# Turned row maxima in another PSUM bank, VectorE's order in attention, one maximum operation per unit, a narrower mask product

### What is the reference?

```python
def _L0_attn_ref(x, Wqkv, bqkv, Wo, bo):
    kqv = (x @ Wqkv + bqkv).reshape(b, s, 3, NUM_HEADS, HEAD_SIZE)
    q, k, v = kqv[:, :, 0], kqv[:, :, 1], kqv[:, :, 2]
    scores = jnp.einsum('bsnh,btnh->bnst', k, q) / math.sqrt(HEAD_SIZE)
    scores = jnp.triu(scores) + -10000.0 * jnp.tril(ones, k=-1)
    attn = jax.nn.softmax(scores, axis=2)
    out = jnp.einsum('bnkq,bknh->bqnh', attn, v)
    return out.reshape(b, s, NUM_HEADS * HEAD_SIZE) @ Wo + bo
...
x = x + 0.5 * _L0_ffn_ref(_layernorm(x), ...)
x = x + _L0_attn_ref(_layernorm(x), Wqkv, bqkv, Wo, bo)
x = x + 0.5 * _L0_ffn_ref(_layernorm(x), ...)
```

### Which lines change?

`m_turn` writes columns 256 to 383 of bank 7 instead of columns 0 to 127 of bank 6, and waits for bank 7's earlier users (`done` or `ot_in`) instead of the a side's; the first half of the a side no longer waits for ScalarE's copy of the maxima, and `weigh` now does. On VectorE `residual` moves ahead of the first two maxima of a step, and `row_stats` from the step's end to behind `divide`. Units 2 and 3 take one maximum operation over four blocks of 128 instead of two over 384 and 128 columns, and `join_blocks` reduces the three values of a row to one. The second pair of mask matmuls of a unit covers 64 columns of a block instead of 128, with a mask made for that.

```diff
@@ -204,12 +204,12 @@
 
 
         pass_bf = sb("pass_bf", [P, 2 * P], BF16, a_ctx)
-        fall_bf = sb("fall_bf", [P, 2 * P], BF16, a_ctx)
+        fall_bf = sb("fall_bf", [P, P], BF16, a_ctx)
         hiT = sb("hiT", [P, 2, S], F32R, a_ctx)
         loT = sb("loT", [P, 2, S], F32R, a_ctx)
         qst = [sb(f"qst{n}", [P, 4, S], F32R, a_ctx) for n in range(3)]
         kst = [sb(f"kst{n}", [P, 4, S], F32R, a_ctx) for n in range(3)]
-        smax = [sb(f"smax{n}", [P, 2, 2, TB], F32, a_ctx) for n in range(2)]
+        smax = [sb(f"smax{n}", [P, 2, 2, 3 + TB], F32, a_ctx) for n in range(2)]
         m_neg = sb("m_neg", [P, 2, 16], F32R, a_ctx)
         mT = [sb(f"mT{n}", [32, P], F32R, a_ctx) for n in range(2)]
         v = [sb(f"v{n}", [P, TB, H, 32], F32, a_ctx) for n in range(2)]
@@ -538,7 +538,7 @@
                 act.wait_ge(s["mt_ps"], g + 1)
                 if g >= 2:
                     act.wait_ge(s["m_in"][g % 2], 64 * (g // 2))
-                nc.scalar.activation(mT[g % 2][:], banks[0:32, 6, 0:P], ACT.Copy).then_inc(s["mt_sb"], 1)
+                nc.scalar.activation(mT[g % 2][:], banks[0:32, 7, D:D + P], ACT.Copy).then_inc(s["mt_sb"], 1)
 
             def exponentials(g, u):
                 act.wait_ge(s["s2"], ROW_UNITS * g + u + 1)
@@ -698,8 +698,6 @@
                         pe.wait_ge(s["v_sb"], 2 * ((step + 3) // 4) + 1)
                     else:
                         pe.wait_ge(s["lo"], 2 * ((step + 4) // 2) + 1)
-                elif 0 <= step + 1 < NG:
-                    pe.wait_ge(s["mt_sb"], step + 2)
                 elif step > STEPS[0]:
                     a_side_left(step - 1)
 
@@ -748,11 +746,11 @@
             def m_turn(g):
 
                 pe.wait_ge(s["m_hi"], 2 * g + 2)
-                last = min(g - 2, NG - 6)
-                a_side_left(last)
-                if last < g - 2:
-                    pe.wait_ge(s["mt_sb"], g)
-                pe.matmul(banks[0:32, 6, 0:P], m_neg[:].rearrange("p a b -> p (a b)"), id_r[:],
+                if g >= 6:
+                    pe.wait_ge(s["done"], g - 5)
+                elif g >= 3:
+                    pe.wait_ge(s["ot_in"], g - 2)
+                pe.matmul(banks[0:32, 7, D:D + P], m_neg[:].rearrange("p a b -> p (a b)"), id_r[:],
                           start=True, stop=True).then_inc(s["mt_ps"], 1)
 
             def pair_free(kind, g, u):
@@ -782,14 +780,16 @@
                 for half in range(2):
                     for odd in range(2):
                         rows = slice(64 * odd, 64 * odd + 64)
-                        w = slice(half * P, half * P + P)
+                        keys = slice(64 * half, P)
+                        fall = fall_bf[rows, 0:P - 64 * half]
                         if u < 2:
-                            dst, fall = o[:, odd, 3 * P:4 * P], fall_bf[rows, w]
+                            dst = o[:, odd, 3 * P + 64 * half:4 * P]
                         else:
                             blocks = o[:, odd, :].rearrange("p (c q) -> p c q", q=P)
-                            dst = blocks[:, 2:4, :] if u < 4 else blocks[:, 1:4:2, :]
-                            fall = fall_bf[rows, w].unsqueeze(1).to_broadcast([64, 2, P])
-                        mm = pe.matmul(dst, pass_bf[rows, w], fall, start=False, stop=True, skip_group_check=True)
+                            dst = blocks[:, 2:4, keys] if u < 4 else blocks[:, 1:4:2, keys]
+                            fall = fall.unsqueeze(1).to_broadcast([64, 2, P - 64 * half])
+                        mm = pe.matmul(dst, pass_bf[rows, half * P:half * P + P], fall, start=False, stop=True,
+                                       skip_group_check=True)
                 mm.then_inc(s["s1"], 1)
 
             def scores(g, u):
@@ -812,6 +812,7 @@
             def weigh(g):
 
                 pe.wait_ge(s["causal"], 8 * (g + 1))
+                pe.wait_ge(s["mt_sb"], min(g + 3, NG))
                 if g % 4 == 0:
                     pe.wait_ge(s["v_sb"], 2 * (g // 4) + 2)
                 if g >= 4:
@@ -1099,24 +1100,31 @@
                     dve.wait_ge(s["m_hi"], 2 * g - 2)
                 o, m = pair_of("bound", g, u), smax[g % 2]
                 if u < 2:
-                    nc.vector.tensor_reduce(m[:, :, u, 3], o, X, ALU.max).then_inc(s["mx"], 1)
+                    dst = m[:, :, u, 6]
                 elif u < 4:
-                    nc.vector.tensor_reduce(m[:, :, u - 2, 2], o[:, :, 0:3 * P], X, ALU.max)
-                    nc.vector.tensor_reduce(m[:, :, u - 2, 0], o[:, :, 3 * P:4 * P], X, ALU.max).then_inc(s["mx"], 1)
+                    dst, o = m[:, :, u - 2, 0:4], o.rearrange("p o (c k) -> p o c k", k=P)
                 else:
-                    nc.vector.tensor_reduce(m[:, :, :, 1], o.rearrange("p o (a k) -> p o a k", a=2), X, ALU.max)\
-                        .then_inc(s["mx"], 1)
+                    dst, o = m[:, :, :, 4], o.rearrange("p o (a k) -> p o a k", a=2)
+                nc.vector.tensor_reduce(dst, o, X, ALU.max).then_inc(s["mx"], 1)
+
+            def join_blocks(g):
+
+                dve.wait_ge(s["mx"], ROW_UNITS * g + 4)
+                m = smax[g % 2]
+                nc.vector.tensor_reduce(m[:, :, :, 5], m[:, :, :, 0:3], X, ALU.max).then_inc(s["joined"], 1)
 
             def put_maxima(g):
 
                 dve.wait_ge(s["mx"], ROW_UNITS * (g + 1))
                 if g >= 1:
                     dve.wait_ge(s["mt_ps"], g)
-                m = smax[g % 2][:].rearrange("p o a j -> p (o a j)")
-                nc.vector.tensor_scalar(m_neg[:, 0, :], m, -1.0, None, ALU.mult).then_inc(s["m_hi"], 1)
+                dve.wait_ge(s["joined"], g + 1)
+                m = smax[g % 2][:].rearrange("p o a j -> p (o a) j")[:, :, 3:3 + TB]
+                hi, lo = (m_neg[:, n, :].rearrange("p (r j) -> p r j", j=TB) for n in range(2))
+                nc.vector.tensor_scalar(hi, m, -1.0, None, ALU.mult).then_inc(s["m_hi"], 1)
                 dve.wait_ge(s["m_hi"], 2 * g + 1)
-                nc.vector.scalar_tensor_tensor(m_neg[:, 1, :], m, -1.0, m_neg[:, 0, :].bitcast(F32),
-                                               ALU.mult, ALU.subtract).then_inc(s["m_hi"], 1)
+                nc.vector.scalar_tensor_tensor(lo, m, -1.0, hi.bitcast(F32), ALU.mult, ALU.subtract)\
+                    .then_inc(s["m_hi"], 1)
 
             def divide(i):
                 dve.wait_ge(s["o_ps"], i + 1)
@@ -1153,14 +1161,14 @@
                 normalise(i)
             dve.wait_ge(bias_in, 64)
             nc.vector.tensor_copy(pass_bf[:], oT[0][:, 0, 0:2 * P]).then_inc(s["masks"], 1)
-            nc.vector.tensor_copy(fall_bf[:], oT[0][:, 0, 2 * P:4 * P]).then_inc(s["masks"], 1)
+            nc.vector.tensor_copy(fall_bf[:], oT[0][:, 0, 2 * P:3 * P]).then_inc(s["masks"], 1)
             combine(FS[0], TB, TB + 2, True)
             for step in STEPS:
+                if 0 <= step - 5 < NT:
+                    residual(step - 5)
                 if 0 <= step + 2 < NG:
                     maximum(step + 2, 0)
                     maximum(step + 2, 1)
-                if 0 <= step - 5 < NT:
-                    residual(step - 5)
                 if step == -4:
                     combine(FS[0], TB + 2, 2 * TB, True)
                 a_side(step, 0)
@@ -1168,6 +1176,8 @@
                     maximum(step + 2, 2)
                 if 0 <= step - 4 < NT:
                     divide(step - 4)
+                if 0 <= step - 6 < NT:
+                    row_stats(step - 6)
                 if step == -4:
                     combine(FS[0], 2 * TB, 2 * TB + 2, True)
                 a_side(step, 1)
@@ -1180,10 +1190,9 @@
                 if 0 <= step - 4 < NT:
                     o_lo(step - 4)
                 if 0 <= step + 2 < NG:
+                    join_blocks(step + 2)
                     maximum(step + 2, 4)
                     put_maxima(step + 2)
-                if 0 <= step - 6 < NT:
-                    row_stats(step - 6)
                 if step == NG + 3:
                     norm_factors(FS[1], 0, NT - 2, 1)
             residual(NT - 1)
@@ -1479,9 +1488,10 @@
 def mask_factors():
 
     r = np.arange(P)
-    last = np.concatenate([64 * half + r[:, None] % 64 + np.zeros((1, P)) for half in range(2)], axis=1)
-    at = np.tile(r, 2)[None, :]
-    return np.concatenate([at <= last, np.where(at > last, -BIG, 0.0)], axis=1).astype(np.float32)
+    query = r[:, None] % 64
+    rows = np.concatenate([r[None, :] == query + 64 * half for half in range(2)], axis=1)
+    fall = np.where(r[None, :] > query, -BIG, 0.0)
+    return np.concatenate([rows, fall, np.zeros((P, P))], axis=1).astype(np.float32)
 
 
 def rows_by_chunk(w):
```

(2 more changed lines are left out.)

### What did one profiled run look like?

How to read it: one execution, slowest core, us unless ns; L and a number is a source line. 1 busy time by engine, 2 the same in 40 slices (tenths; PEclk the granted TensorE clock), 3 DMA queues, 4 the chain that set the end, 5 groups by cost and what they waited for, 6 DMA issues and landing times.

```text
span 698.1 us, 11324 instructions
## 1 busy us (share of the span) xinstructions
PE 536.8 (77%) x3970; PEld 435.9 (62%) x3970; DVE 414.5 (59%) x854; ACT 261.5 (37%) x416; POOL 234.8 (34%) x318
## 2 busy tenths in 40 slices
PE   1889959999804568979988988775598994999940
PEld 0589859999802446545655655443377984999940
DVE  5577745555646775466677656523648662565537
ACT  2743423333401024455465354451454541333310
POOL 0226742444421313233333223230014770344430
PEclk9999998999955675898999999886599995999985
DMA  6673866666171675174165270000203555344229
GB/s 217 189 224 119 253 143 175 205 200 208 62 254 59 77 92 78 22 88 73 22 93 70 27 93 2 3 1 0 71 1 95 171 175 111 107 126 127 90 92 330
DMA packets 63678, 79.26 MB, mean 114 GB/s; under 512 B 16396, under 2 KB 50124, under 8 KB 63628
## 3 DMA queue, kind: packets, MB, share of 16 engines
q1 hardware_dynamic: 56812, 59.89, 38.2%
q0 software_dynamic: 6816, 18.69, 7.4%
HBM read 34.27 MB, written 31.34 MB: 94 GB/s over the span
## 4 chain that ended last, share of the span: by engine, by line
PE 37%; DVE 13%; issue 6%; POOL 5%; ACT 4%; DMA 4%; SPq 2%; DVEq 0%; POOLq 0%; ACTq 0%
PE banks L317 7%; PE banks L826 7%; PE banks L319 6%; PE banks L318 6%; POOL sorted_x L499 4%; PE banks L808 3%; DVE x L1230 2%; PE banks L1004 1%; PE banks L779 1%; DVE x L1236 1%; DVE smax L1107 1%; ACT prob L549 1%; PE banks L1022 1%; PE banks L837 1%; DMA kst<-hiT 1%
## 5 line engine op out<-in xcount | busy, mean ns | idle before, releaser
L506 POOL DMA_INDIRECT token_y<-ys,goal x78 | 74.8, 958 | 120.5 <-DVE ys L1417 108.9
L549 ACT ACTIVATE prob<-banks 128x1024 f32<-128x1024 f32 x80 | 80.3, 1027 | 34.7 <-PE banks L808 34.2
L499 POOL DMA_INDIRECT sorted_x<-xn,slot x64 | 65.6, 1026 | 26.1 <-issue 18.9
L317 PE MATMUL banks<-eh,exh 128*128 x156 | 55.5, 356 | 0.0
L826 PE MATMUL banks<-prob,v 128*32 128x128 f32 (+3 forms) x512 | 47.3, 520 | 9.6 <-DVE x L1136 9.5
L1104 DVE TENSOR_REDUCE smax<-banks 128x2 f32<-128x768 f32 x32 | 30.6, 955 | 39.4 <-PE banks L792 39.3
L450 POOL TENSOR_SCALAR_AFFINE_SELECT prob<-prob 128x256 f32<-128x256 f32 x96 | 36.8, 407 | 49.7 <-ACT prob L549 49.7
L318 PE MATMUL banks<-el,exh 128*128 x156 | 52.1, 334 | 0.0
L319 PE MATMUL banks<-eh,exl 128*128 x156 | 52.0, 334 | 0.0
L808 PE MATMUL banks<-qst,kst 50*128 50x512 f32 (+3 forms) x256 | 41.2, 382 | 10.0 <-DVE smax L1105 8.3
L317 PE MATMUL banks<-eh,ehh 128*128 x156 | 44.2, 283 | 4.3 <-DVE ehl L1410 4.3
(11 more groups left out here) (176 smaller groups left out, 1454.3 us busy)
## 6 DMA issues: line engine op xcount, KB each, us to landing
stage<-sorted_x SPq DMA_DIRECT2D x40, 256.0 KB, 3.0
stage<-w_exp SPq DMA_DIRECT2D x16, 608.0 KB, 4.8
sorted_x<-blank SPq DMA_DIRECT2D x1, 5160.0 KB, 22.3
sorted_x<-blank SPq DMA_DIRECT2D x4, 1290.0 KB, 7.6
prob<-token_y SPq DMA_DIRECT2D x8, 512.0 KB, 7.4
qst<-hiT SPq DMA_DIRECT2D x32, 128.0 KB, 4.1
kst<-hiT SPq DMA_DIRECT2D x32, 128.0 KB, 5.4
eh<-token_y SPq DMA_DIRECT2D x8, 512.0 KB, 7.4
```

The costliest lines, as they stand in the source:

```text
L317: pe.matmul(out_ap, xhi, whi, start=first, stop=False)
L499: pool.indirect_dma_start(out=sorted_x[f], out_offset=bass.IndirectOffsetOnAxis(ap=slot[:, i:i + 1], axis=0), in_=xn[:, i, :], in_offset=N ...
L506: pool.indirect_dma_start(out=token_y, out_offset=bass.IndirectOffsetOnAxis(ap=goal[:, 2 * p + c:2 * p + c + 1], axis=0), in_=ys[p % 2][:, ...
L549: nc.scalar.activation(prob_all[:, (ROW_UNITS * g + u) % NPR, :, :], pair_of("score", g, u), ACT.Exp, scale=HD ** -0.5).then_inc(s["p"], 1)
```

### How fast was the old version?

| what | before |
|---|---|
| median of 3 runs | 696.92 us |
| the profiled execution: its own time, its span | 699.92 us, 698.1 us |
| PE busy over the span | 536.8 us (77%) |
| VectorE (DVE) busy | 414.5 us (59%) |
| ScalarE (ACT) busy | 261.5 us (37%) |
| mean granted TensorE clock, share of full | 0.872 |
| 14 us of attention, 370 to 384 us: PE, DVE, ACT busy | 11.99, 10.17, 7.91 us |
| 14 us of attention, 410 to 424 us: PE, DVE, ACT busy | 10.75, 8.70, 6.69 us |

### Did it help?

Run time went down by 3.4%.

The changed kernel takes 674.44 us (median of 4 runs, 668.96 to 678.98) against 698.09 us for the kernel before in the same comparison; the ratio is 0.9659 with a 95% interval of 0.958 to 0.9738. In later rounds on another occasion it took 673.63 us against 695.4 us, ratio 0.9684 (0.9645 to 0.9723). The change gains 22 to 24 us; 10 us was forecast.

The account below looks back on a forecast made before the run. The prediction took TensorE to bound the kernel in attention; gains of 6, 5, 1.5 and 2 us sum to 14.5 us, less 4 us for new waits, giving 686.5 us, range 678.5 to 694.

Parts of the forecast that it names:

- The direction forecast: Whole kernel: faster by over 0.5% with chance 0.82, within 0.5% 0.12, slower by over 0.5% 0.06.
- 6 us for the a side: Attention, a side's first half: with the maxima in bank 7 it no longer waits for ScalarE's copy; 6 us gained.
- 5 us for the product with v: Attention: with the residual first, its 9.5 us wait goes; last steps wait about 0.7 us for the copy; 5 us gained.
- 1.5 us for score units: Score units' waits for the second maximum: one operation replaces two, 0.16 us less per unit; 1.5 us gained.
- 4 us taken off for new waits: Attention: a faster TensorE meets busy VectorE sooner, so more waits for maxima appear; 4 us off the gain.
- a smaller mask product: Mask product on the chain: a quarter of its columns go, about 0.2 us a step; 2 us gained.
- the shared queue of maxima, residual and product with v: Output-side bank: if TensorE waits 0.6 us more per step than it gains in 16 steps, about 706 us.
- Mask and maximum: Score units and mask products: 1.5 us from the single maximum operation and 2 us from the narrower mask.

### Why was the prediction too small?

The main cause of the outcome is the residual's place ahead of the maxima together with the other bank for the turned maxima. With these two alone the kernel took 675.02 us, ratio 0.9715 (0.9671 to 0.9759) to the kernel before; the whole change had 0.9684 in the same rounds. Both take idle time from TensorE, and a large part of what they gain is a granted clock that falls less often: between the second and the last copy of the maxima TensorE's busy time went from 160.2 us in the kernel before to 146.6 us with these two alone, for as many matmuls, and its idle time from 26.5 to 16.4 us. The direction forecast was right; the size was not: 686.5 us, 10.4 us below the 696.92 us that stood then, is less than half of the gain, and the measured 674.44 us lies below the range of 678.5 to 694 us.

*The step that failed: waits were priced at their own length.* The prediction summed idle microseconds (6 us for the a side, 5 us for the product with v, 1.5 us for score units, 4 us taken off for new waits), and had no term for the clock. For the whole change idle time fell by 8.2 us, near the 8.5 us of that sum; busy time fell by 12.9 us, where the forecast had 2 us for a smaller mask product. In each of the three late steps of attention (410 to 450 us before, with no projection work to fill TensorE) the kernel before waited 2.3 to 2.6 us for the residual, 7.2 us together; behind each wait the granted clock fell to 0.50 for some 3 us, and the product with v took 3.3 to 3.8 us in place of 2.36 us. With the wait left in but filled with useless products the clock stayed at 1.00 and the three steps shrank from 39.73 to 35.24 us. So in these traces the wait cost 7.2 us as idle time and 4.5 us as clock, and the new order on VectorE alone indeed took 11.6 us from these steps. The second price is not paid every time: with the mask and maximum operations changed alone, one wait of 2.56 us was followed by half clock and the next, as long, by full clock, and the whole kernel with the filled waits, at a ratio of 0.9983 (0.9942 to 1.0024), is not clear of the kernel before. The Trainium skill says in "TensorE: Matmul & The Clock Gate", Part 1, that the array runs at 1.2 GHz when it has been idle and at 2.4 GHz when busy; by that rule a wait has such a second price, and the traces agree, with 0.50 behind the three waits and 1.00 when they are filled, but for the one wait just named.

*The residual's wait: 5 us forecast, 9.6 us measured in the late steps.* The waits alone came out near the forecast, in part by luck. The wait for the residual fell from 9.5 to 0.6 us; in its place came 2.8 us for ScalarE's copy, 2.4 us of it in the late steps, and 1.4 us in which the transpose of the maxima waits for the residual in bank 7. That is 4.7 us less. The forecast took off 4.5 us but named only about 0.7 us in each of the last steps for it, and did not count the transpose's wait. What it missed is the clock behind the waits.

*The copy's wait: 6 us forecast.* In the six full steps in the middle of attention (332 to 410 us before, all at full clock) adding the bank to the order took them from 77.48 to 72.64 us, 0.8 us a step, which is the 0.7 us wait that was counted. In the five early steps (263 to 332 us before) it was more: 68.21 us with the order alone, 59.78 us with both, 8.4 us where five waits of 0.7 us are 3.5 us. Of these 8.4 us, 6.2 us are less busy time of TensorE (58.47 to 52.32 us, for 473 and 478 matmuls) and 2.3 us are less idle time. The mean clock rose from 0.82 to 0.92; at 0.82 of 68.21 us some 25 us ran at half clock, at 0.92 of 59.78 us some 10 us (the share short of full, doubled, times the length). That the vanished waits for the copy are what kept the clock up is argued from these rows; no kernel filled those waits.

*The bank without the order is a loss.* The prediction counted bank and order as separate terms, and named the shared queue of maxima, residual and product with v as the way to a slower kernel. That mechanism is real: the bank alone made the transpose of the maxima wait 24.1 us for the residual, and the kernel took 710.78 us, ratio 1.0206. The order removes it. It was right not to forecast it for the whole change, but the terms of bank and order could not be sized one by one and added.

*Mask and maximum: 3.5 us forecast, none measured.* Alone they gave a ratio of 0.9989 (0.9953 to 1.0026), which leaves room for a gain of 3.3 us at most. The operations themselves did shrink as rows said: two maxima of 956 and 417 ns became one of 1217 ns. The Trainium skill, in "VectorE: DVE Perf Modes", in the section on the TRN2 errata, gives a VectorE operation that reads PSUM a fixed term of 120 cycles at 0.96 GHz beside its elements, 125 ns for the operation saved (an estimate from that page's figures). The trace agrees in kind and has more, 156 ns less for the same 1024 elements. The forecast took 1.5 us from the waits for maxima by this; with mask and maximum alone they were 10.5 us in place of 9.4 us. The mask product, forecast 0.06 us shorter, was 0.03 us shorter (0.23 to 0.20 us) on the chain of waits. On top of order and bank the late steps became 0.5 us shorter together; two full steps became 0.25 us longer each (12.02 to 12.27 us and 12.56 to 12.82 us), and a half-clock stretch of some 7 us at 368 us, seen in both traces of the changed kernel and not in that of order and bank, made the middle steps 3.2 us longer in all. Why the clock falls at just that place was not settled.

*The 4 us taken off because a faster TensorE meets VectorE sooner* were about right in kind: waits for maxima rose from 9.4 us to 12.5 us, and 11.8 us of these were there with order and bank alone.

### What carries over to other kernels?

Price a TensorE wait with the granted clock of the windows behind it: a wait that is followed by a stretch at 0.50 costs more than its length. Here one of 2.3 to 2.6 us cost 1.5 us more where the clock fell behind it, which it did in most steps and not in all. When a transfer of one bank to another queue is weighed, look at what stands ahead of the work that frees the new bank; moving a small operation ahead of two long ones on VectorE turned a loss of 14 us into part of a gain of 20. And parts of a change that remove waits of the same engine are not to be added up one by one; the kernel with both has to be thought through, or run.

### What did the runs show of the hardware?

Useless work can make a kernel's stretch shorter: 18 extra bf16 products of 512 columns, put where TensorE would have stood idle, took 4.5 us from three steps of 13.2 us, since the clock stayed at full. And less idle time in total need not mean a better clock: in the six middle steps of attention (332 to 410 us before) the kernel before has some 9 us of idle TensorE and runs at 1.00 throughout, while the changed kernel, with 5.5 us of it (75.86 less 70.39), has 0.96. A single wait doesn't decide it either: of two waits of 2.56 us, one step apart in the kernel with mask and maximum changed alone, one was followed by 0.50 and one by 1.00.
